# Attention: the shifts by the maxima open the accumulation of the exponential scores

**Profiler page.** How to read it: one execution, slowest core, us unless ns; L and a number is a source line. 1 busy time by engine, 2 the same in 40 slices (tenths; PEclk the granted TensorE clock), 3 DMA queues, 4 the chain that set the end, 5 groups by cost and what they waited for, 6 DMA issues and landing times. The chain is left out here.

```text
span 2143.1 us, 43536 instructions
## 1 busy us (share of the span) xinstructions
PE 2012.8 (94%) x15392; PEld 1479.0 (69%) x15392; DVE 1649.0 (77%) x3905; ACT 1457.8 (68%) x2669; POOL 975.8 (46%) x1120
## 2 busy tenths in 40 slices
PE   6999999799986999999599978999999999999998
PEld 3555555466655888888466656778877887777776
DVE  4888887478857888888579957777877887787775
ACT  2666666155535888888356645778877887788886
POOL 3444443245530444434445432664465346544443
PEclk9999999699997999999789987999999999999999
DMA  2000000000003111111100002111121112111111
GB/s 58 8 8 8 8 8 2 18 3 3 2 2 112 45 45 51 45 45 45 33 13 12 9 12 70 61 50 45 50 60 52 43 60 60 41 40 40 51 53 57
DMA packets 64054, 76.41 MB, mean 36 GB/s; under 512 B 8864, under 2 KB 34592, under 8 KB 63840
## 3 DMA queue, kind: packets, MB, share of 16 engines
q1 hardware_dynamic: 63840, 73.63, 11.3%
HBM read 71.12 MB, written 2.49 MB: 34 GB/s over the span
## 5 line engine op out<-in xcount | busy, mean ns | idle before, releaser
L1157 DVE TENSOR_TENSOR m_hp<-m_h,m_hp 128x512 fp32r<-128x512 f32 x768 | 625.6, 830 | 227.2 <-ACT m_hp L1055 222.0
L967 POOL TENSOR_TENSOR m_yT<-m_yT,m_yg 128x512 f32<-128x512 f32 x152 | 241.8, 1591 | 485.1 <-DVE m_yg L1170 485.1
L1053 ACT ACTIVATE m_h<-m_psR,m_b1f 128x512 f32<-128x512 f32 x512 | 355.3, 694 | 154.8 <-PE m_psR L1286 124.2
L1055 ACT ACTIVATE m_hp<-m_psR,m_b1f 128x512 fp32r<-128x512 f32 x512 | 352.4, 688 | 0.0
L1284 PE MATMUL m_psR<-m_xe,m_ws 128*128 128x512 f32 x768 | 316.9, 413 | 0.0
L363 ACT ACTIVATE xa_E<-xa_psB 120x512 f32<-120x512 f32 x384 | 208.5, 595 | 145.1 <-PE xa_psB L628 145.1
L1284 PE MATMUL m_psY<-m_hp,m_ws 128*128 128x512 f32 x768 | 302.8, 394 | 2.3 <-DVE m_hp L1157 2.3
L1286 PE MATMUL m_psR<-m_xe,m_ws 128*128 128x512 f32 x768 | 304.5, 396 | 0.0
L1285 PE MATMUL m_psR<-m_xe,m_ws 128*128 128x512 f32 x768 | 303.5, 395 | 0.0
L1286 PE MATMUL m_psY<-m_hp,m_ws 128*128 128x512 f32 x768 | 302.9, 394 | 0.0
L1285 PE MATMUL m_psY<-m_hp,m_ws 128*128 128x512 f32 x768 | 300.7, 392 | 0.0
(11 more groups left out here) (201 smaller groups left out, 3764.0 us busy)
## 6 DMA issues: line engine op xcount, KB each, us to landing
m_gs<-m_gd SPq DMA_DIRECT2D x192, 256.0 KB, 3.2
m_raw<-in_m_w SPq DMA_DIRECT2D x48, 256.0 KB, 3.8
out_x<-X SPq DMA_DIRECT2D x8, 256.0 KB, 3.7
xa_cx<-in_ctx SPq DMA_DIRECT2D x32, 60.0 KB, 1.8
xa_cx<-in_ctx SPq DMA_DIRECT2D x16, 120.0 KB, 2.2
xa_wT<-in_xa_w SPq DMA_DIRECT2D x2, 256.0 KB, 2.7
m_gd<-m_gT SPq DMA_DIRECT2D x32, 8.0 KB
X<-in_x SPq DMA_DIRECT2D x1, 256.0 KB, 2.8
```

Of the source, the lines that this page charges most:

```text
L967: tt(yT[:, k % 2, :], yT[:, k % 2, :], yg[:, e % 2, :], ALU.add).then_inc(y_summed, 1)
L1053: nc.scalar.activation(h32[:, f, :], psR[:, f, :], GELU, bias=bias)
L1055: nc.scalar.activation(hp[:, g % 2, HI, f, :], psR[:, f, :], GELU, bias=bias).then_inc(h_ready, 1)
L1157: nc.vector.tensor_tensor(hp[:, g % 2, LO, f, :], h32[:, f, :], hp[:, g % 2, HI, f, :], ALU.subtract).then_inc(hlo_ready, 1)
```

**Starting point.**

| | us |
|---|---|
| time, median of 3 runs | 2146.31 |
| lowest and highest | 2145.48, 2149.24 |
| the profiled execution's own time | 2144.86 |
| its span | 2143.1 |
| TensorE matmul busy | 2012.8 (94%) |
| TensorE weight load busy | 1479.0 (69%) |
| VectorE busy | 1649.0 (77%) |
| ScalarE busy | 1457.8 (68%) |
| GpSimd busy | 975.8 (46%) |

**Reference program.**

```python
scores = jnp.einsum('bhqd,bhkd->bhqk', Q, K) / jnp.sqrt(jnp.float32(HEAD_DIM))
scores = jnp.where(causal, scores, jnp.finfo(scores.dtype).min)   # the causal one only
attn = jax.nn.softmax(scores, axis=-1)
out = jnp.einsum('bhqk,bhkd->bhqd', attn, V)
```

**Modification.** The shift matmuls come first in the accumulation of psB, with the `start` flag, and the score matmuls last, with the `stop` flag and the increment of `b_full`. In the causal attention the masks stay between the two. The wait for the maxima now stands ahead of the shifts and so ahead of the scores, and the wait for the exponentials of the round before is one for both banks.

```diff
--- before.py
+++ after.py
@@ -609,36 +609,34 @@
                             nc.tensor.matmul(psB[:, a, :].rearrange("s (h t) -> s h t", h=4)[:, :, 0:w],
                                              part_of[mine, 3 - q, :], cm[mine, 1, :, P - w:P], start=False, stop=False)
 
+            def shifts(n, rnd):
+                k = rnd // 2
+                pe.wait_ge(nmT_ready, 2 * n + k + 1)
+                after(pe, e_ready, 8 * n + 2 * rnd)
+                for j in range(4):
+                    for a in range(2):
+                        _, mine = rows(n, rnd, 1, a)
+                        nc.tensor.matmul(psB[0:S, a, P * j:P * j + P], selm[mine, j, :], nMT[mine, k, :],
+                                         start=j == 0, stop=False)
+
             def scores(n, rnd):
                 k = rnd // 2
                 pe.wait_ge(qbd_ready, 2 * n + k + 1)
                 for a in range(2):
                     _, mine = rows(n, rnd, 1, a)
-                    after(pe, e_ready, 8 * n + 2 * rnd + a - 1)
                     o = QW + S * batch(n, k)
                     nc.tensor.matmul(psB[0:S, a, :], QK[mine, n % 3, o:o + S], Qbd[mine, n % 2, k, :, :],
-                                     start=True, stop=False)
-
-            def scores_shifted(n, rnd):
-                k = rnd // 2
-                pe.wait_ge(nmT_ready, 2 * n + k + 1)
-                for j in range(4):
-                    for a in range(2):
-                        _, mine = rows(n, rnd, 1, a)
-                        mm = nc.tensor.matmul(psB[0:S, a, P * j:P * j + P], selm[mine, j, :], nMT[mine, k, :],
-                                              start=False, stop=j == 3)
-                        if j == 3:
-                            mm.then_inc(b_full, 1)
+                                     start=False, stop=True).then_inc(b_full, 1)
 
             def bunch(p, rnd):
                 if has(p + 1):
                     maxima_scores(p + 1, rnd)
                 if has(p):
-                    scores(p, rnd)
+                    shifts(p, rnd)
                 if causal:
                     masked(p, rnd)
                 if has(p):
-                    scores_shifted(p, rnd)
+                    scores(p, rnd)
 
             def values(n, rnd):
                 k = rnd // 2
```

**Outcome.** Change in run time: +1.8%.

The changed kernel takes 2183.76 us (median of 3 runs, 2182.46 to 2188.02) against 2146.31 us: a ratio of 1.0176, with a 95% interval of 1.0149 to 1.0202. It is slower by 37.5 us. The profiled spans are 2180.7 and 2143.1 us, so the two traces show 37.6 us of difference.

The account below looks back on a forecast made before the run. TensorE was taken to set the pace in the three attention stages, its exponential side the longer. Laid-bare waits for the copied maxima, 48 x 0.49 + 16 x 0.26 = 28 us, gave 2174 us, range 2150 to 2204.

Parts of the forecast that it names:

- The work of a round keeps its length: Exponential side, all 256 rounds: swapping 0.95 us of scores and 0.32 us of shifts leaves each round's work equally long.
- way to a faster kernel: Values' weights load under the last score pass: 0.17 us less in 256 rounds, 44 us against 28, 2130 us; faster 0.13.
- The laid-bare copy costs 0.49 us in the first cross attention: First round of each of 32 iterations: exponential side waits for ScalarE's copy of the maxima, opening 0.49 us late.
- The second cross attention pays 0.26 us in each of 16 iterations, and nothing makes that up: Last attention: the copy ends at 1165.93, scores opened at 1165.79; 0.26 us lost in each of 16 iterations, not recovered.
- In the causal attention row groups run past each other, so I expect no blocking; it pays the copy's wait: Causal stage: masks of one side don't hold the other's; only the copy's wait costs, an estimated 0.49 us in 16 iterations.
- Blocking: Causal masks: if row groups block, 0.95 us of scores stands partly alone in 64 rounds, so the range reaches further up.

**Why the prediction came near the time, and by partly wrong steps.**

The kernel went from 2146.3 to 2183.8 us. The forecast was 2174 us, with a range of 2150 to 2204: the direction was right, and the sum 10 us short. That it came so near is partly luck. It counted 14 us that didn't come (2 in the first cross attention, 8 in the causal one, 4 in the second), and left out 21 us that did (6 in the first, 15 in the causal one); 3 us stay unattributed.

**The main cause.** With the shifts first, each thing that the shifts need stands in front of the 0.95 us of score matmuls that used to hide it. (The maxima side is the row groups that write psA, the exponential side those that write psB.) 19.5 us of the loss lie in the first cross attention and 15.0 us in the causal one. In the first, 0.42 us in round 0 of each of 32 iterations (13.4 us) is the wait for ScalarE's copy of the maxima: with the transpose ahead of this copy issued two pieces earlier, that round was back at its old length, and the kernel took 2168.5 us. The other 6 us there are a slower release of the shifts in rounds 1 and 3. In the causal one, the masks of the exponential side were held behind waiting masks of the maxima side: with the order of before put back there alone, an iteration fell from 14.71 to 13.77 us, and the kernel took 2170.4 us. With the masks issued apart, the earlier transpose and one redundant wait fewer, the kernel took 2147.3 us, a ratio to before of 0.9995 (0.9985 to 1.0004). So with these causes taken away nothing of the loss is left. The repairs carry small gains of their own, though: the earlier transpose alone is worth 2 us under the order of before, and what the masks issued apart would gain there wasn't run.

**"The work of a round keeps its length": right where no wait stands in front.** Scores and shifts take 1.28 us to the values in either order when no wait stands in front (1.287 before, 1.283 after). The forecast's way to a faster kernel, that shifts in front would be cheaper by 0.17 us a round because the values' weights load under the last scores, didn't come: the values still start 0.09 us after the last score pass has streamed. In one round of the trace after that pass starts at 127.27; it takes 0.43 us, as two such passes lie 0.43 us apart in the causal rounds (531.57 and 532.00); and the values start at 127.79.

**"The laid-bare copy costs 0.49 us in the first cross attention": right in mechanism, a little large.** It measured 0.42 us. The forecast gave 0.12 us to the way from the end of the copy to the first shift; it took 0.05 (126.47 to 126.52).

**A term was missing there.** Rounds 1 and 3 grew by 0.10 us each, 6 us in all. The shifts carried two waits, for the maxima on the weight load itself and for the exponentials in an instruction of its own ahead of it. Their first weight load came 0.12 us after the end of the exponentials; with the wait for the maxima left out in these rounds it came after 0.05 us, and the rounds shrank by 0.09 us.

**"The second cross attention pays 0.26 us in each of 16 iterations, and nothing makes that up": wrong.** Round 0 did grow, by 0.19 us, but round 1 shrank by 0.17: there TensorE used to wait for VectorE to empty the second maxima bank (done at 1168.42, 0.19 us into a round 1 of the trace before), and the longer round 0 gave VectorE this time. An iteration took 11.95 us before and 11.96 after, 0.1 us in all instead of 4.

**"In the causal attention row groups run past each other, so I expect no blocking; it pays the copy's wait": this step failed.** A mask that starts ahead of masks before it in program order had been seen, and taken for freedom without a limit. Blocking was kept only as the reason for the upper end of the range. (The rows were also misread: one mask of the other side had already started at 500.85, and the mask at 500.86 stands nine places, not twelve, behind the first of those at 500.88.) The trace after shows the limit. Between shifts and scores the program has eight masks of each side in pairs by turns. The first four of the exponential side ran past up to six waiting matmuls (two second passes of scores and four masks); the next pair started only as those two passes began, at 530.91 against 530.90, and the last pair only as the first waiting masks began, at 531.34 against 531.33: each time with six waiting ahead of it again, three on each row group of the maxima side. The scores, last in line, started 1.20 us into the round instead of some 0.8, and three of four rounds grew by 0.32 to 0.33 us. In the fourth a wait of 0.34 us for VectorE and the exponentials that stood there before was hidden by the delay. The wait for the copy of the maxima, to which the forecast gave 0.49 us, is hidden too: round 0 is 0.01 us longer to its values than the rounds without that wait. With the masks issued apart, an undisturbed round fell from 2.15 to 1.74 us.

The limit isn't six in all: in the kernel with the masks issued apart, the earlier transpose and one wait fewer, a mask started at 487.44 with seven matmuls waiting ahead of it, one, three and three on the other row groups. Three waiting on one row group fits both, and in the 60 causal rounds of each of the eight traces in which both sides work no matmul started with more than three waiting ahead of it on any one row group. No run varied that number, so it is a reading of these traces and not a tested rule.

The Trainium skill, page "TensorE: Matmul & The Clock Gate", section "The mechanism", says of matmuls on different row groups: "strict FIFO, no reordering". The traces differ: the first masks of the maxima side stand ahead of all masks of the exponential side in the program, and after the change they started at 531.33, when six of these had already started, the earliest at 530.62. The measurement decides: starts keep no program order across row groups, within a short window. By the page's rule the masks would all have waited for the maxima scores, and the chain would have been 0.96 us of these (530.37 to 531.33), 0.56 of masks (504.73 to 505.29 in the kernel before) and 0.95 of scores (531.57 to 532.52), 2.47 us as an estimate from these rows, where 2.15 was measured.

**What to carry to other kernels.**

Ask of each matmul that opens an accumulation what it waits for, and put the one whose inputs are ready first in front, since work that stands behind a wait can't hide it. If a late input must open, make it earlier on the engine that produces it; here moving one transpose was worth 15 us, 13 of them the wait that it hid. Where row groups run side by side, issue the longer side's chain in one run, since in these traces a row group with three matmuls waiting held all that followed in the program. And before a new wait is counted as lost time, look whether the next stretch waits for another engine that would use it to catch up.

**What the runs showed of the hardware.**

- Matmuls on free row groups start ahead of waiting ones on busy row groups, seven of them at 487.44, but in the causal rounds never with more than three waiting on one row group; 0.41 us of a 2.15 us round hung on that.
- A weight load came 0.05 us after the release when the wait that ended last was on the load itself (126.47 to 126.52, and 127.64 to 127.69), and 0.12 us after it when that wait was in an instruction of its own ahead of the load (128.97 to 129.09).
- TensorE counted as busy through all of this. Busy matmul time rose from 2012.8 to 2046.2 us with the same 15,392 matmuls, as two of four row groups working is a busy engine on the page.
